# Two batch loops written out with constant addresses in a four-stage transformer kernel

**Trace summary.** One profiled execution on the slowest core, in us unless ns is written; L12 is line 12 of the kernel. 1 busy time (PEld: TensorE's weight loads), 2 busy tenths in 40 slices (PEclk: granted clock), 3 DMA queues, 4 the chain that ended last, 5 costly groups with the idle time before them and its releaser, 6 DMA issues. The chain is left out here.

```text
span 4398.5 us, 71293 instructions
## 1 busy us (share of the span) xinstructions
PE 3972.4 (90%) x24296; PEld 2392.6 (54%) x24408; DVE 3135.4 (71%) x4729; ACT 2277.7 (52%) x3560; POOL 1962.4 (45%) x1490
## 2 busy tenths in 40 slices
PE   4888888867997899999999999999997999899999
PEld 1544444545896433333333333333334888789998
DVE  4666666644222588777877878777877999889998
ACT  1555445556664555555555555555554333345554
POOL 1000000025600655555555555555421999844444
PEclk8999999998998899999999999999998999999999
DMA  3222222241322000000000000000002000000000
GB/s 75 32 31 31 31 31 31 31 157 49 120 77 78 10 5 5 5 5 5 5 5 6 6 6 6 6 6 5 1 1 67 0 0 0 10 16 8 8 8 9
DMA packets 87889, 108.77 MB, mean 25 GB/s; under 512 B 14577, under 2 KB 59633, under 8 KB 87153
## 3 DMA queue, kind: packets, MB, share of 16 engines
q1 hardware_dynamic: 79426, 88.34, 8.7%
q0 software_dynamic: 8192, 16.79, 1.3%
HBM read 41.13 MB, written 37.75 MB: 18 GB/s over the span
## 5 line engine op out<-in xcount | busy, mean ns | idle before, releaser
L1761 ACT ACTIVATE c_probs<-c_ps_scores,c_shift,c_key_scale 128x512 f32<-128x512 f32 x1024 | 741.1, 774 | 660.3 <-PE c_ps_scores L1821 660.3
L449 DVE TENSOR_REDUCE a_neg_max<-a_ps_max 128x1 f32<-128x384 f32 (+3 forms) x704 | 428.9, 638 | 264.3 <-PE a_ps_max L580 259.7
L1575 POOL TENSOR_TENSOR c_square<-c_raw 128x512 f32<-128x512 f32 x238 | 268.5, 1128 | 763.9 <-ACT c_raw L1778 763.9
L1821 PE MATMUL c_ps_scores<-c_queries,c_keys 64*128 64x512 f32 x2048 | 582.4, 645 | 15.2 <-issue 15.2
L1582 POOL TENSOR_TENSOR c_inverse<-c_norm,c_power 128x8 f32<-128x8 f32 x256 | 555.1, 2168 | 13.3 <-DVE c_norm L1670 7.2
L1835 PE MATMUL c_ps_out<-c_probs,c_v 128*64 128x512 f32 x2048 | 553.1, 618 | 1.2 <-DVE c_outT L1710 1.1
L1704 DVE RECIPROCAL c_rsum<-c_ps_sum 128x512 f32<-128x512 f32 x128 | 429.7, 3357 | 135.7 <-PE c_ps_sum L1845 135.1
L1821 PEld LDWEIGHTS c_ps_scores<-c_queries,c_keys 64*128 64x128 f32 x2048 | 154.6, 185 | 371.6 <-ACT c_probs L1761 207.2
L511 ACT ACTIVATE a_probs<-a_ps_st 128x768 f32<-128x768 f32 x256 | 207.5, 811 | 285.0 <-PE a_ps_st L593 285.0
L578 PE MATMUL a_ps_max<-a_heads_k,a_heads_q 128*128 128x128 bf16 (+3 forms) x992 | 272.6, 313 | 68.0 <-DVE a_neg_max L449 35.4
L2424 POOL TENSOR_TENSOR d_weights<-d_expd,d_total 128x2048 f32<-128x2048 f32 x64 | 231.9, 3624 | 179.9 <-DVE d_total L2460 179.9
(11 more groups left out here) (284 smaller groups left out, 8606.2 us busy)
## 6 DMA issues: line engine op xcount, KB each, us to landing
a_heads_q<-a_parts_q SPq DMA_DIRECT2D x192, 64.0 KB
a_heads_k<-a_parts_k SPq DMA_DIRECT2D x192, 64.0 KB
b_sorted_rows<-b_nothing SPq DMA_DIRECT2D x46, 256.0 KB, 3.1
b_w_in<-b_sorted_rows SPq DMA_DIRECT2D x46, 256.0 KB, 2.9
routed_given<-b_w_in SPq DMA_DIRECT2D x46, 256.0 KB, 2.0
out_dram<-x_rows SPq DMA_DIRECT2D x64, 64.0 KB, 1.5
b_w_in<-in_w_W SPq DMA_DIRECT2D x1, 2048.0 KB, 10.1
b_w<-in_w_W SPq DMA_DIRECT2D x8, 256.0 KB
```

The costliest lines, as they stand in the source:

```text
L449: nc.vector.tensor_reduce(neg_max[:, qt, h:h + k], ps_max[:, u % 2, 0:k * cols].rearrange("p (h c) -> p h c", c=cols), AX.X, ALU.max, nega ...
L1575: nc.gpsimd.tensor_tensor(square[i % 2][:, :], raw[i % RAWS][:, :], raw[i % RAWS][:, :], ALU.mult).then_inc(square_ready, 1)
L1761: nc.scalar.activation(probs[pair % 2][:, kt, odd, :], ps_scores[:, 2 * half + odd, :], ACT.Exp, bias=shift[:, h:h + 1], scale=key_scale[p ...
L1821: last = mm(ps_scores[:, 2 * half + odd, :], keys[par][own, pair, kt * P:(kt + 1) * P], queries[par][own, pair, :], start=True, stop=True)
```

**Timings so far.**

| what | value |
|---|---|
| median of 3 runs | 4401.15 us (4397.65 to 4401.3) |
| the profiled execution's own time | 4400.27 us |
| its span in the profile | 4398.5 us |
| TensorE matmuls busy | 3972.4 us (90%) |
| VectorE busy | 3135.4 us (71%) |
| ScalarE busy | 2277.7 us (52%) |
| GpSimd busy | 1962.4 us (45%) |
| mean granted TensorE clock | 0.974 of full speed |

**Task.**

```python
x = x + L0_attn(layernorm(x))   # causal, 16 heads of 8, ALiBi bias, softmax, output projection
x = x + L0_ffn(layernorm(x))    # router picks 2 of 8 experts per row, 128 -> 512 -> 128
x = x + L1_attn(layernorm(x))   # 16 heads of 64, queries and keys scaled to unit length:
                                #   softmax(scale * qn @ kn^T) @ v, output projection
x = x + L1_ffn(layernorm(x))    # soft experts: 64 experts x 32 slots, dispatch and combine softmax
```

**Change tried.** In `pipeline` of both attention stages the loop of the hardware over a register becomes a loop of the Python program that builds the kernel. The twelve middle steps are written out like the others, with constant batch numbers, on each engine. A wait of VectorE in the second stage, which was made only for batches with a constant number, is now made for all batches but the first.

```diff
@@ stage_causal_attention, pipeline
                 step(0, None, None, 1, 0, None, None)
                 step(1, 0, None, 0, 0, 0, None)
                 step(2, 1, 0, 1, 1, 0, 0)
-                with eng.Fori(0, (BATCHES - 4) // 2) as i:
+                for i in range((BATCHES - 4) // 2):
                     step(2 * i + 3, 2 * i + 2, 2 * i + 1, 0, i + 1, i + 1, i)
                     step(2 * i + 4, 2 * i + 3, 2 * i + 2, 1, i + 2, i + 1, i + 1)
@@ stage_cosine_attention, VectorE
                 def take_final_statistics(b):
                     if isinstance(b, int):
-                        dve.wait_ge(final_rstd_ready, b)
+                        above_zero(dve, final_rstd_ready, b)
```

**Outcome.** Faster: a run takes 1.1% less time than it did.

| | before | after |
|---|---|---|
| median | 4400.88 us (4397.65 to 4401.3, 4 runs) | 4349.89 us (4345.6 to 4354.86, 4 runs) |
| ratio | | 0.9885, 95% interval 0.9873 to 0.9897 |
| the profiled execution's own time | 4400.27 us | 4354.86 us |
| span in the profile | 4398.5 us | 4353.1 us |
| instructions in the profile | 71293 | 66836 |

The change saves 51.0 us. Three lines of the page of the changed kernel: the second is the group of instructions where the second stage's idle time of the earlier trace rows stood, the third counts the DMA packets, of 16 KB each, of one of the two queues that bring in code.

The account below looks back on a forecast made before the run. TensorE was taken to set the pace in both attention stages; removing the jumps back would save 27.6 us in the first and 23.1 us in the second, 50.8 us in all, giving 4351 us (range 4342 to 4362).

Parts of the forecast that it names:

- What sets the pace: Both attention stages: TensorE sets the pace, busy for 112.5 of 117.1 us between two turned batches of the second stage.
- the price of a jump: Five jumps back in each attention stage, all on the path: 27.6 us in the first, 23.1 us in the second.
- the distance between equal points: Neighbouring batches: ten steps with five jumps against ten plain ones, 543.05 against 515.4 us and 1194.03 against 1170.9 us.
- a pipeline that refills: After each jump back in both attention stages: refilling makes the cost more than the idle time of 15.9 and 15.2 us.
- a rival in which long straight code is fetched worse: Each of 20 written-out steps stops for about 5 us, losing 100 us, ending at 4450 us; chance of slower 0.03.
- Registers against constants: Waits of the middle steps: constant addresses take register work out, but TensorE hides that already; nothing counted.
- The added wait: VectorE, second stage: the wait on final statistics, absent inside the old loop, is met a whole batch earlier; no size given.

**Why the prediction was right.**

The prediction was 4351 us (4342 to 4362); the measured median is 4349.89 us. The main cause is TensorE's own jump from the end of a loop body back to its start, ten times in the kernel, each time some 3 us of standing still and then some us at half its clock: a kernel in which TensorE alone kept its loops, with all other engines written out, took 4397.9 us, the time of the kernel before within its interval (ratio 0.9996, 0.9987 to 1.0006).

- **What sets the pace, and where the cost sits.** The prediction said that TensorE paces both attention stages and that the price of a jump is on the path in full. It is: ten steps with five jumps among them fell by 27.7 us in the first stage and ten such steps by 22.3 us in the second, together 50.0 of the 51.0 us by which the median fell. In the kernel with four jumps in place of ten, on TensorE alone, the time was 4369.49 us, 19.6 us above the changed kernel, 4.9 us for each jump.

- **Sizing it by the distance between equal points.** The prediction took the price from steps with a jump against steps without one, 50.8 us, and not from the 31.1 us of idle time that the waits show. That was the decisive step: the idle time alone would have given 4370 us. The distance holds all of the cost, whatever it is made of.

- **What the rest is made of.** The prediction called the part beyond the idle time a pipeline that refills. That was not what the trace shows. Around one jump of the second stage TensorE stood for 3.24 us, and then its granted clock was 0.50 for 2.1 us and 0.76 over the next 2.5 us, before it was 1.00 again: 1.65 us of lost full speed, and 4.9 us with the idle time, beside the 4.83 us by which the step was longer than a plain one. At a jump of the first stage the clock was 0.50 (1.2 in place of 2.4 GHz) for the 4.3 us after the idle stretch and 0.71 over the next 2 us, and the step across it was 5.62 us longer than a plain one. At all ten jumps the speed lost to the clock (1.45 to 3.11 us) agrees within 0.25 us with what the step was longer by, less the idle time (1.23 to 2.89 us), so the idle time and the clock account for the whole price, and nothing is left for a pipeline to refill. The sum was not touched by this, as it was taken from distances.

- **Why a jump takes 3 us.** Prediction and measurement agree on the size; the cause was left open there. TensorE's branch records last 3.4 to 3.9 us when they go back over a body of two steps (in the second stage 987 matmuls and as many weight loads), 83 ns when they go straight on, and at most 355 ns when they go back over a few instructions: ten such tiny loops set in at the same places left the time at 4349.87 us. With bodies of four steps a jump cost 4.9 us, no more than with two. So the price belongs to a jump to code that lies far back, and does not grow with the length of the body from two steps to four. How far back is far was not measured. The packets of code point to the reason: 172 of them went over one queue when TensorE had its ten long jumps, whether or not the other engines looped, 165 when it had four, and 150 when it had none or only tiny ones; and in the kernel before one such packet moved during each of the ten branches, 0.8 to 1.6 us after its start, and none in the 8 us ahead. That the engine stands until its code is brought in again fits all of this, but no run held the fetch back or away, and the branch goes on for over 2 us behind the packet, so the cause of the whole 3.4 us is argued and not shown. The Trainium skill, "Advanced Engine Details and Errata", section "ISA Cache", gives the cache for code as 32 KB (128 KB on TensorE) in lines of 16 KB, of which there are only two; the packets are of that size here (2.82 MB in 172), but no run here shows how much code TensorE holds. The Trainium skill, section "Control Flow Timing" of the same page, gives about 108 ns for a compare-and-branch: the tiny loops' median of 142 ns, over branches back and straight on, is somewhat above it, the other engines' medians of 45 to 62 ns are about half of it, and TensorE's branch over a whole body, at 3442 ns in the median, is far from it.

- **Straight code costs nothing.** The prediction argued from the first pass of each loop, whose code was new and whose steps were as short as later ones, against a rival in which long straight code is fetched worse and the time ends at 4450 us. The twelve steps newly written out take 51.53 to 51.54 us in the first stage and 117.15 to 117.20 us in the second, the last as little as the first.

- **Registers against constants.** The prediction counted nothing for them. Steps of TensorE with registers took 117.09 to 117.11 us and those with constants 117.15 to 117.20 us, so on TensorE there is nothing to gain, rather under a tenth of a us a step to lose. Where only the other engines had registers, plain steps of the first stage took 51.61 us in place of 51.53: as little, the other way.

- **What it passed over.** It said that every engine jumps, but asked only of TensorE what a jump costs. With TensorE written out and all other engines in loops the kernel took 4356.41 us, 6.5 us above the changed one, and 6.2 us of that stand in its trace as longer steps (4.94 us in the second stage, 1.23 in the first): ScalarE too stops at each of its jumps in the second stage, for 2.11 to 2.33 us, and TensorE then waits 0.80 to 1.02 us for it. In the kernel before these stops lay under TensorE's. As the change took the jumps from every engine, the step did not matter to the sum.

- **The added wait** of VectorE on the statistics did not show: the plain steps of the second stage took 117.16 to 117.20 us, beside 117.08 and 117.09 us before.

**What to carry to other kernels.**

If the engine that sets the pace runs a loop with a large body, compare a step across the end of the body with one inside it: the difference, times the number of jumps, was what writing the loops out was worth here (50.8 us by that sum, 51.0 us measured), and a longer body gets its share of it (on TensorE four jumps in place of ten left 19.6 of 48.0 us). Take the jumps from every engine near the critical path and not from the slowest alone, since the next one's stop appears when the first is gone (6.5 us here). Loops over a few instructions can stay: ten of them did not change the time.

**What the runs showed of the hardware that was not expected.**

- TensorE's taken branch over a long body is recorded as 3.4 to 3.9 us, one over a few instructions as at most 355 ns. ScalarE's branch over a long body is recorded as some 45 ns, but with no other engine to wait for its next work comes 2.11 to 2.33 us late: on that engine the stop is in the gap behind the branch and not in its record.
- Behind each stop of TensorE of 2.9 to 3.5 us the granted clock was 0.50 within a us of the first matmul. In the kernel before this happened at all ten jumps, and made each of them 1.2 to 2.9 us dearer than its idle time.
- One queue's packets of code, of 16 KB each, can be counted in the profile. They fell from 172 to 150 when TensorE's ten long jumps went, and did not change with the other engines' loops.
